# A graph layer with a mixture of experts: the projection software-pipelined by a pair of tiles, and the first gathers waiting only for their data

## The edit

The loop of the projection is shifted by half a pair: VectorE computes the statistics of pair i+1 and normalises it while pair i is still being projected, TensorE turns pair i+1 between the projection and the gram products of pair i, and SyncE loads x two pairs ahead. ScalarE squares the centred rows. The normalised rows get a 129th column of ones for each half, so each gram product delivers the head sums as its last column and the separate products with ones go; one TensorE step at the end turns that column into a row. The gathers for the first buffer wait for the sorted rows and the stored k and v rows and no longer for mix_w and the constants, which are set earlier or later; half of acc is zeroed by ScalarE. The branch for nodes with over 64 edges waits inside its condition.

```diff
-PJ = 9
+PJ = 7
...
-        nh = sb(prj, "nh", [P, 2, D])
+        nh = sb(prj, "nh", [P, 2, HALVES, P + 1])
...
-            def move_pairs(lo, hi, first):
+            def move_pairs(lo, hi):
                 with sp.Fori(lo, hi) as i:
-                    sp.wait_ge(S["x_free"], i + 1)
-                    load_x(i + 1, first)
                     store_pair(i)
+                    sp.wait_ge(S["x_free"], i + 2)
+                    load_x(i + 2, 0)
+                    stored(i)
 
             sp.sem_inc(S["st_free"], 1)
-            move_pairs(0, AT_START, 0)
+            sp.wait_ge(S["x_free"], 1)
+            load_x(1, 0)
+            move_pairs(0, AT_START)
...
+            for i in range(AT_RING - 2, NT // 2):
                 store_pair(i)
-            store_pair(NT // 2 - 1)
+                if i + 2 < NT // 2:
+                    sp.wait_ge(ring_out[(2 * i + 4 - RING) // RUN], 16 * RUN)
+                    sp.wait_ge(S["x_free"], i + 2)
+                    load_x(i + 2, RING)
+                stored(i)
 
...
-            sp.wait_ge(S["mix_ready"], 1)
-            sp.dma_start(xsd[ZONE:ZONE + TOK, :].rearrange("(b p) f -> p b f", p=P),
-                         bcast(zrows[:, :].unsqueeze(1), [P, 2, XW])).then_inc(S["zone_out"], 16)
-
+            sp.wait_ge(S["place_ready"], 2)
             flag = sp.value_load(counts[0:1, 1:2], min_val=0, max_val=1)
             with sp.If(flag > 0):
                 with sp.Fori(0, NT) as t:
                     sp.wait_ge(S["o_qfree"], t + 1)
                     sp.dma_start(qst[0][:, :], sqd[bass.ds(t * P, P), 0:D]).then_inc(S["o_qin"], 16)
-            sp.wait_ge(S["over_done"], 1)
+                sp.wait_ge(S["over_done"], 1)
...
-            pool.wait_ge(S["mix_ready"], 1)
-            for s in range(SLOTS):
-                g.memset(iota8[:, s:s + 1], float(s)).then_inc(S["kv_ready"], 1)
-            pool.wait_ge(S["kv_ready"], UNROLL + SLOTS)
+            pool.wait_ge(S["place_ready"], 2)
             pool.wait_ge(S["st_free"], NT // 2 + 1)
+            pool.wait_ge(S["kv0_ready"], 1)
 
             flag = pool.value_load(counts[0:1, 1:2], min_val=0, max_val=1)
             with pool.If(flag > 0):
+                pool.wait_ge(S["mix_ready"], 1)
+                for s in range(SLOTS):
+                    g.memset(iota8[:, s:s + 1], float(s)).then_inc(S["o_const"], 1)
...
+            def turn_pair(i):
+                for b in range(2):
+                    pe.wait_ge(S["xn_ready"], 2 * i + b + 1)
+                    for c in range(HALVES):
+                        ins = nc.tensor.transpose(ps_t[:, b, c * P:(c + 1) * P], xn[:, b, c * P:(c + 1) * P], ident[:, :])
+                    ins.then_inc(S["xt_ps"], 1)
+
+            def project_pair(i, more=True):
+                for b in range(2):
+                    pe.wait_ge(S["xnt_ready"], 2 * i + b + 1)
+                    for c in range(HALVES):
+                        mm(ps_q[:, b, 0:D], xnt[:, b, c, :], wq[:, c, :], start=(c == 0), stop=(c == HALVES - 1))
+                    for c in range(HALVES):
+                        ins = mm(ps_kv[:, b, :], xnt[:, b, c, :], wkv[:, c, :], start=(c == 0), stop=(c == HALVES - 1))
+                    ins.then_inc(S["proj_ps"], 1)
+                if more:
+                    turn_pair(i + 1)
+                for b in range(2):
+                    pe.wait_ge(S["nh_ready"], 2 * i + b + 1)
+                    for c in range(HALVES):
+                        ins = mm(ps_g[:, c * (P + 1):(c + 1) * (P + 1)], nh[:, b, c, 0:P], nh[:, b, c, :], start=False,
+                                 stop=False, skip_group_check=True)
+                    ins.then_inc(S["gram_ps"], 1)
+                pe.wait_ge(S["kvst_ready"], 2 * i + 2)
+
...
+            pe.wait_ge(S["sum_diag"], 1)
+            for c in range(HALVES):
+                ins = mm(ps_small[:, c * P:(c + 1) * P], ones[:, :], xc[:, c, 0:P], start=True, stop=True)
+            ins.then_inc(S["sum_row"], 1)
...
+            def deviations(i):
+                for b in range(2):
+                    act.wait_ge(S["var_ready"], 2 * i + b + 1)
+                    ac(rstd[:, b, :], mv[:, b, 1:2], ACT.Sqrt, bias=eps_ln).then_inc(S["std_ready"], 1)
+
+            def turned_pair(i, first):
+                for b in range(2):
+                    act.wait_ge(S["xt_ps"], 2 * i + b + 1)
+                    ac(xnt[:, b], ps_t[:, b, 0:D].rearrange("p (c f) -> p c f", c=HALVES), ACT.Copy).then_inc(S["xnt_ready"], 1)
+                for b in range(2):
+                    act.wait_ge(S["xc_ready"], 2 * i + b + 1)
+                    ac(sq[:, b, :], xc[:, b, :], ACT.Square).then_inc(S["sq_ready"], 1)
+                for b in range(2):
+                    nc.scalar.copy(stg[:, bass.ds(2 * i + b - first, 1), 2 * D:3 * D].rearrange("p a f -> p (a f)"), xn[:, b, :])\
+                        .then_inc(S["xn_kept"], 1)
+                for b in range(2):
+                    act.wait_ge(S["hss_ready"], 2 * i + b + 1)
+                    ac(hss[:, b, :], hss[:, b, :], ACT.Sqrt, bias=zero_col, scale=1.0 / (DK - 1)).then_inc(S["hstd_ready"], 1)
+                act.dma_start(out[bass.ds(2 * P * i, 2 * P), :].rearrange("(b p) f -> p b f", p=P),
+                              bcast(zrows[:, 0:D].unsqueeze(1), [P, 2, D])).then_inc(S["blank_out"], 16)
+
+            deviations(0)
             act.wait_ge(S["ffn_const"], 5)
+            with act.Fori(0, AT_RING) as i:
+                turned_pair(i, 0)
+                deviations(i + 1)
+            with act.Fori(AT_RING, NT // 2 - 1) as i:
+                turned_pair(i, RING)
+                deviations(i + 1)
+            turned_pair(NT // 2 - 1, RING)
+
+            act.sem_inc(S["xrow_ready"], 1)
+            act.sem_inc(S["vb_ready"], 1)
...
-                ac(kv[k][:, :, 0:2 * D], bcast(zero_col.unsqueeze(2), [P, SLOTS, 2 * D]), ACT.Copy).then_inc(S["kv_ready"], 1)
+                ac(kv[k][:, :, 0:2 * D], bcast(zero_col.unsqueeze(2), [P, SLOTS, 2 * D]), ACT.Copy)\
+                    .then_inc(S["vb_ready"] if k < UNROLL - 1 else S["kv_ready"], 1)
+            ac(acc[:, NT // 2:, :], bcast(zero_col.unsqueeze(2), [P, NT // 2, SW]), ACT.Copy).then_inc(S["kv_ready"], 1)
...
-            def pair(i, first):
-                pl = chain(dve, S["dve_pjl"], i, PJ)
-
-                def row(b, part):
-                    return stg[:, bass.ds(2 * i + b - first, 1), part * D:(part + 1) * D].rearrange("p a f -> p (a f)")
-
-                for b in pairs:
-                    dve.wait_ge(S[f"x_in{b}"], 16 * i + 16)
-                    ins = v.bn_stats(st6[:, b, :], row(b, 1))
-                pl(ins, carry=True)
+            def row(i, b, part, first):
+                return stg[:, bass.ds(2 * i + b - first, 1), part * D:(part + 1) * D].rearrange("p a f -> p (a f)")
+
+            def stats(i, b, first):
+                dve.wait_ge(S[f"x_in{b}"], 16 * i + 16)
+                return v.bn_stats(st6[:, b, :], row(i, b, 1, first))
+
+            def moments():
                 for b in pairs:
                     v.bn_aggr(mv[:, b, :], st6[:, b, :]).then_inc(S["var_ready"], 1)
+
+            def normal_rows(i, first, pl):
                 for b in pairs:
                     dve.wait_ge(S["std_ready"], 2 * i + b + 1)
                     pl(v.reciprocal(rstd[:, b, :], rstd[:, b, :]))
                     dve.wait_ge(S["var_ready"], 2 * i + b + 1)
                     dve.wait_ge(S["xn_kept"], 2 * i + b + 1)
-                    ts(xn[:, b, :], row(b, 1), mv[:, b, 0:1], rstd[:, b, :], ALU.subtract, ALU.mult)\
+                    ts(xn[:, b, :], row(i, b, 1, first), mv[:, b, 0:1], rstd[:, b, :], ALU.subtract, ALU.mult)\
                         .then_inc(S["xn_ready"], 1)
                 dve.wait_ge(S["xn_ready"], 2 * i + 2)
                 dve.sem_inc(S["x_free"], 1)
+
+            def pair(i, first, first_next):
+                pl = chain(dve, S["dve_pjl"], i, PJ)
+
+                def evict(b):
+                    dve.wait_ge(S["proj_ps"], 2 * i + b + 1)
+                    tt(row(i, b, 0, first), ps_q[:, b, 0:D], bias[:, 0:D], ALU.add).then_inc(S["q_ready"], 1)
+                    dve.wait_ge(S["st_free"], i + 1)
+                    tt(kvst[:, b, :], ps_kv[:, b, :], bias[:, D:3 * D], ALU.add).then_inc(S["kvst_ready"], 1)
 
                 xn4 = xn[:, :, :].rearrange("p b (h d) -> p b h d", h=H)
                 for b in pairs:
...
                 pl(ins)
                 pl(ts(hsum[:, :, :], hsum[:, :, :], 1.0 / DK, None, ALU.mult))
                 for b in pairs:
-                    ins = tt(xc[:, b, :].rearrange("p (h d) -> p h d", h=H), xn4[:, b],
-                             bcast(hsum[:, b, :].unsqueeze(2), [P, H, DK]), ALU.subtract)
-                pl(ins)
-                pl(tt(sq[:, :, :], xc[:, :, :], xc[:, :, :], ALU.mult))
+                    tt(xc[:, b, :].rearrange("p (h d) -> p h d", h=H), xn4[:, b],
```

(138 more changed lines are left out.)

## The program it belongs to

```python
xn = layernorm(x)
# attention over the edges
k, q, v = (xn @ W.T + b for each of the three), k and v turned per head by rel_att, rel_msg
score = sum(q[dst] * k[src], per head) * rel_pri / sqrt(32)
attn  = softmax of score over the edges with the same dst
agg   = segment_sum(v[src] * attn, dst)
gnn   = (agg @ Wa.T + ba) * alpha + xn * (1 - alpha)
# linear attention: per head, n = (xn - mean) / (std + eps), std with ddof=1
kn, vn = kln_weight * n + kln_bias, vln_weight * n + vln_bias
mix   = xn @ (kn.T @ vn / N) + xn
x     = x + gnn + mix
# two of eight experts
h     = layernorm(x)
x     = x + h + sum over the two: w_e * (gelu(h @ W1[e] + b1[e]) @ W2[e] + b2[e])
```

## Where the time went without the edit

| What | Before |
|---|---|
| time, median of 3 | 3339.12 us |
| the profiled execution: time, span | 3337.45 us, 3335.7 us |
| granted TensorE clock, mean of the span | 0.907 |
| busy TensorE / VectorE / ScalarE / GpSimd | 2627.3 / 2581.6 / 1210.2 / 2242.5 us |
| chain that ended last | issue 29%, GpSimd 26%, VectorE 15%, DMA 12%, TensorE 12% |
| DMA over the span | 211 GB/s mean |

### Profiler output for the unedited kernel

The page is one execution under the profiler, slowest core; times in us unless marked ns, Lnnn a source line. Parts: engine busy times, 40 slices in busy tenths (PEclk is TensorE's granted clock), DMA queues, the critical chain, the costliest instruction groups (busy, mean ns, idle before and its releaser), DMA issues.

```text
span 3335.7 us, 54778 instructions
## 1 busy us (share of the span) xinstructions
PE 2627.3 (79%) x10981; PEld 2063.5 (62%) x10982; DVE 2581.6 (77%) x6126; ACT 1210.2 (36%) x2772; POOL 2242.5 (67%) x2189
## 2 busy tenths in 40 slices
PE   6478388887877778877878877887877878778698
PEld 4244266666666666666666666666665666666587
DVE  5788688988888788878888878888888888885221
ACT  2122234444343334334433434343333434334322
POOL 6353377777777777777777777777777777773122
PEclk8789799999989999899889989888999999989899
DMA  3265577778777777877777777777777777864452
GB/s 111 63 229 212 161 237 231 233 245 253 234 220 229 247 224 222 248 231 232 216 232 235 231 223 245 224 215 245 222 231 237 232 230 216 245 207 146 133 163 59
DMA packets 409787, 704.63 MB, mean 211 GB/s; under 512 B 117910, under 2 KB 266514, under 8 KB 409626
## 3 DMA queue, kind: packets, MB, share of 16 engines
q0 software_dynamic: 170752, 464.76, 47.3%
q1 hardware_dynamic: 210538, 212.50, 20.2%
q10 hardware_dynamic: 28464, 27.03, 2.6%
HBM read 683.67 MB, written 75.09 MB: 227 GB/s over the span
## 4 chain that ended last, share of the span: by engine, by line
issue 29%; POOL 26%; DVE 15%; DMA 12%; PE 12%; DVEq 4%; ACT 1%; POOLq 1%; SPq 1%; ACTq 0%
POOL kv L408 22%; DMA kv<-kv_table,idx 7%; PE ps_h L1029 2%; DMA routed_rows<-xrow,rowi 2%; PE ps_y L1038 2%; POOL out L417 2%; DVEq L1553 2%; POOL routed_rows L413 2%; DVE prod L1514 1%; PE ps_kv L857 1%; PE ps_out L930 1%; PE ps_sum L887 1%; DVE wv L1539 1%; PE ps_hid L923 1%; DMA out<-ryst,rtok 1%
## 5 line engine op out<-in xcount | busy, mean ns | idle before, releaser
L408 POOL DMA_INDIRECT kv<-kv_table,idx x1760 | 1768.1, 1005 | 536.9 <-issue 512.2
L887 PE MATMUL ps_sum<-wv,ident 128*128 128x264 f32 x3536 | 974.8, 436 | 394.4 <-DVE wv L1539 394.0
L887 PEld LDWEIGHTS ps_sum<-wv,ident 128*128 128x128 f32 x3536 | 748.6, 216 | 599.9 <-DVE wv L1539 454.3
L1514 DVE TENSOR_TENSOR prod<-kv,q_ps 128x2048 f32<-128x2048 f32 x220 | 502.5, 2284 | 301.3 <-DMA kv<-kv_table,idx 288.0
L1539 DVE TENSOR_TENSOR wv<-kv,soft_ps 128x1056 f32<-128x1056 f32 x442 | 550.8, 1246 | 0.0
L1518 DVE TENSOR_REDUCE ex<-prod 128x64 f32<-128x2048 f32 x220 | 502.0, 2282 | 14.9 <-DVE rmine L1654 13.0
L930 PE MATMUL ps_out<-rw,rhid 128*128 128x256 f32 x1904 | 503.3, 424 | 0.0
L930 PEld LDWEIGHTS ps_out<-rw,rhid 128*128 128x128 f32 x1904 | 394.7, 212 | 104.0 <-issue 43.1
L923 PE MATMUL ps_hid<-rxst,rw 128*128 128x256 f32 x1888 | 426.9, 379 | 0.0
L923 PEld LDWEIGHTS ps_hid<-rxst,rw 128*128 128x128 f32 x1888 | 354.1, 190 | 45.7
L1090 ACT COPY m_tab<-nmax 128x8 f32 x220 | 44.1, 200 | 687.3 <-DVE corr L1533 686.4
(11 more groups left out here) (374 smaller groups left out, 3290.6 us busy)
## 6 DMA issues: line engine op xcount, KB each, us to landing
rw<-L_ffn_W SPq DMA_DIRECT2D x120, 1024.0 KB
qst<-sorted_rows SPq DMA_DIRECT2D x222, 128.0 KB
kv<-kv_table,idx POOLq DMA_INDIRECT x1760
w_all<-L_ffn_W ACTq DMA_DIRECT2D x16, 1024.0 KB, 7.9
fx<-sorted_rows SPq DMA_DIRECT2D x60, 256.0 KB
rxs<-routed_rows SPq DMA_DIRECT2D x60, 256.0 KB, 3.7
kv_table<-kvst SPq DMA_DIRECT2D x50, 256.0 KB, 2.0
stg<-x SPq DMA_DIRECT2D x50, 128.0 KB, 2.4
```

The lines of the kernel that those rows point to most:

```text
L408: pool.indirect_dma_start(out=dst_ap, out_offset=None, in_=table, in_offset=bass.IndirectOffsetOnAxis(ap=idx_ap, axis=0), bounds_check=bou ...
L887: ins = mm(ps_sum[k % 2][:, 0:SW], ident[:, :], wv[:, s * SW:(s + 1) * SW], start=(s == 0), stop=(s == SLOTS - 1))
L1514: return tt(prod[:, :].rearrange("p (s f) -> p s f", s=SLOTS), kv[k][:, :, 0:D], bcast(q, [P, SLOTS, D]), ALU.mult)
```

## Expected

The prediction took VectorE to bound the projection's pairs and GpSimd's unpaused gathers to carry the attention loop. Projection 28 us plus handover 22 us made 50 us: 3288 us, range 3264 to 3312.

## On the chip

The edit saved 0.76% of the run time.

The changed kernel takes 3314.78 us, median of four runs (3309.98 to 3318.62), beside 3338.91 us of the kernel before (median of four): 24 us less, ratio 0.9924 with a 95% interval of 0.9912 to 0.9937. The forecast stood at 3288 us, and the time lies just above its range. The profiled execution has a span of 3308.3 us, 27.4 us less than before.

The account below looks back on a forecast made before the run.

Parts of the forecast that it names:

- 28 forecast: Projection, 25 pairs: pipelining fills VectorE's waits with the next pair's statistics, and squares leave VectorE; 28 us gained in all.
- 22 forecast: Handover: first eight gathers no longer wait behind the memset of acc and the constants; 22 us gained.
- 6, 6, 7 and 8: Projection gains in us: six pairs from 35 to 98 us, four from 143 to 187, three to 231, last eleven.
- x loaded two pairs ahead should recover half: Three pairs from 187 to 231 us: earlier load of x recovers half of about 14 us of excess.
- a pair bound by VectorE at 9.1 to 9.3 us: Projection: a steady pair falls from about 10.0 us to 9.1 to 9.3 us, bound by VectorE.
- the 0.69 us of the squares: Projection: the squares, 0.69 us a pair, leave VectorE.
- three pairs of 14.7 us: Projection, 187 to 231 us: three pairs took 14.7 us each and hold about 14 us of excess.
- The premise on GpSimd: Attention loop: GpSimd gathers without pause from the first edge gather, so the loop moves with GpSimd's and VectorE's entry.
- a fourth buffer that waits for the first weighing: Handover: this wait makes the gain 22 us, less than the 30 us by which the first gathers move.
- named these weights: Handover: expert weights must still land before the first sum; no separate size given.
- The slower side: ScalarE: alternating squares and square roots reload tables, two 1.28 us loads a pair, about 64 us, some 3350 us; slower 0.05.

## Afterwards

### Why the prediction was wrong

- **The direction and the places were right.** The kernel became faster by 24 us where 50 were forecast. By stages the projection gave 15.2 us (28 forecast) and the handover with the first pass of the loop (its first 32 gathers) 13.2 us (22 forecast). The forecast's own figures for the projection, 6, 6, 7 and 8, add up to 27, and 50 us less than 3339 are 3289, not 3288; neither slip matters here.

- **The step that failed in the projection: "x loaded two pairs ahead should recover half", and with it a pair bound by VectorE at 9.1 to 9.3 us.** A wait for x had no term in the forecast. A late pair of the changed kernel took 9.6 us (before 10.4), and VectorE was not its bound. The load is two pairs ahead by its index only. The statistics that read x moved a pair ahead as well, and SyncE issues the load behind both stores of the pair: issued at 287.77 us, wanted at about 289.5 us. Before, the distance was 7.3 us and VectorE has no wait for x in the profile; after, it waited 41.8 us for 24 loads, more than the 32.3 us of waits for TensorE and ScalarE that the pipelining had removed. This is the main cause of the missing gain: with nothing changed but the load, issued at the start of the pair and ahead of the stores, the kernel took 3283.25 us in place of 3314.78, ratio 0.9822 to the kernel before in place of 0.9924, and the wait for x was 2.6 us. The early pairs, which gained 1.5 us in place of 6, then ran at 7.85 us each until the gathers of the edge blocks on GpSimd stopped them.

- **How late the load is, in numbers.** The steps of x in the chain that ended last are 2.1 to 2.5 us in the quiet late pairs from 270 to 308 us (5.6 us at worst, beside the scatters). A load issued 1.8 us ahead of its use is thus late even there. The Trainium skill, "DMA: Bandwidth & Descriptors", section "Anatomy of one DMA", gives a transfer issued by GpSimd a fixed cost of about 2.0 us, whatever its size, most of it the receipt of the last write. The loads of x are issued by SyncE; their 2.1 to 2.5 us lie close to that figure.

- **What the pipelining is worth was sized too low.** With the load out of the way a late pair takes 8.4 us, not 9.1 to 9.3, and the whole projection, which gave 15.2 us, gives 48.4 us. The forecast took little more off a pair of 10.0 us than the 0.69 us of the squares, though the waits for TensorE and ScalarE that the pipelining removes were 32.3 us over 25 pairs, 1.3 us a pair. Two errors of opposite sign, this one and the wait for x, partly hid each other, so the total came nearer to the forecast than its terms did.

- **The squares were priced where they bought nothing.** With them put back on VectorE, ahead of the wait, the changed kernel took 3313.49 us, ratio 0.9926 beside 0.9924, and the wait for x fell from 41.8 to 24.7 us. Here, work taken from an engine that waits for something else lengthened the wait.

- **The "three pairs of 14.7 us" were miscounted.** The forecast saw 14 us of excess in the stretch from 187 to 231 us of the kernel before and half of it given back by the earlier load. These 44 us hold four evicted pairs (second evictions start at 200.55, 210.12, 219.65 and 230.77 us), about 11 us each, so an excess of about 4 us was there, not 14. The stage that covers three of these pairs, with the window fill ahead of them, became 1 us longer.

- **The premise on GpSimd held from the second pass on, not in the first.** The forecast had GpSimd issue without a pause from the first edge gather, but for a fourth buffer that waits for the first weighing. The first gather starts 44 us earlier, 29 of them gained in the handover, about the 30 forecast; but then GpSimd stands 2.4 us for a free buffer and 14.2 us for VectorE's placed rows. VectorE, in turn, lost 10 us to TensorE, which waited 14.3 us for the first expert's weights. The forecast named these weights and took the handover's gain at 22 us all the same; it measured 13.2. With the first gathers held until ScalarE had zeroed its buffers, 23 us longer, only 8.6 us of the delay reached the second pass, which shows that the head start is largely slack; the weights then landed 5 us sooner, so the early gathers delay what the first pass waits for. With the weights loaded earlier, TensorE began 14 us earlier and the second pass only 3.2 us, because the 75 KB table that VectorE needs ahead of its first product then landed at 364 us. So the weights are one of several loads that end last there together; which order of them is best was not tried.

- **The slower side did not come.** Squares, copies and square roots alternate on ScalarE without one table load from 35 us to the end of the projection; the first after it is at 356.96 us, and both counts of table loads in the loop, 114 and 165, are those of before.

### What to carry to other kernels

When a loop is shifted by a stage, count the lead of every load again, in microseconds from its issue to the instruction that reads it, and not in indices: both ends may have moved, and an issue behind a store waits for that store's data. A wait that only replaces others does not show in busy times; compare the lists of waits of the two kernels, and before moving work off an engine ask whether it waits for something that does not move with it. A head start given to one engine is worth what the others can follow; look at what the first pass needs besides the data that come earlier.

### What the hardware showed that was not expected

- A small load waited long for large ones issued after it. The 75 KB table that VectorE reads ahead of its first product, issued by ScalarE, took 7.2 us from issue to landing in the changed kernel; with the first expert's two 1 MB weights issued 1.2 to 2.2 us behind it by SyncE, it took 23.7 us, and 24.1 us with x loaded early as well. The Trainium skill, "Trainium Kernel Development and Optimization", section "Key Constraints", says that the DMAs of all queues run on the same 16 engines and interleave; these times agree.
- Gathers slowed the loads beside them. From the issue of the bias behind these weights to TensorE's first product with them it took 13.4 us in the changed kernel, with gathers running all the time (355.83 to 369.21 us), 10.5 us in the kernel before, where the gathers start within it (381.34 to 391.79 us), and 8.6 us with the first gathers held (355.69 to 364.24 us).
- A higher granted TensorE clock gave nothing while x was late. Three executions had the projection of the changed kernel: its own, the one with the weights loaded earlier and the one with the gathers held. From the first pair's second eviction to the sixth's, the mean granted clock was 1.00 (its upper level, 2.4 GHz, throughout), 0.93 and 0.93 (the lower, 1.2 GHz, for a part), and these five pairs took 52.3, 51.8 and 51.1 us.
